# The depthwise convolution of a Mamba block, issued inside the input projection's loop

### Which function is being tuned?

```python
xn = _layernorm(x, ln_g, ln_b)
xz = xn @ W_in
xh, z = (xz[..., :D_INNER], xz[..., D_INNER:])
xc = jax.nn.silu(_causal_depthwise_conv(xh, conv_w, conv_b))
dbc = xc @ W_x
dt = jax.nn.softplus(dbc[..., :DT_RANK] @ W_dt + b_dt)
...
y = _selective_scan(dt, Bm, Cm, xc, A) + D * xc
y = y * jax.nn.silu(z)
out = y @ W_out
```

### What was edited?

The body of the convolution loop becomes a function `conv_dt(dt)`, unchanged, and is issued within the projection's loop: after the projection of `ot` for `ot` from 2 to 17 comes `conv_dt(ot - 2)`. The separate loop is gone.

```diff
+        psdc = [pf[4], pf[5], pb[0][:].bitcast(F32), pb[1][:].bitcast(F32)]
+
+        def conv_dt(dt):
+            xc = xcs[dt % 2]
+            p.dma(xc[:, 3:2051], xh_s[b, dt], q="qs")
+            c0 = fA[0] if dt % 2 == 0 else fA[2]
+            c1 = fA[1] if dt % 2 == 0 else fA[0]
+            p.memset(xc[:, 0:3], 0, eng="g")
+            p.ts(c0[:], xc[:, 3:2051], cw[:, dt * 4 + 3: dt * 4 + 4], MULT,
+                 s2=cb[:, dt:dt + 1], op1=ADD)
+            p.stt(c1[:], xc[:, 2:2050], cw[:, dt * 4 + 2: dt * 4 + 3], c0[:], MULT, ADD)
+            p.stt(c0[:], xc[:, 1:2049], cw[:, dt * 4 + 1: dt * 4 + 2], c1[:], MULT, ADD)
+            p.stt(c1[:], xc[:, 0:2048], cw[:, dt * 4 + 0: dt * 4 + 1], c0[:], MULT, ADD)
+            p.act(xc[:, 3:2051], c1[:], AF.Silu)
+            p.dma(xc_s[b, dt], xc[:, 3:2051], q="qg")
+            for c in range(4):
+                p.mm(psdc[c][0:96, :], Wx_sb[:, dt * 96:(dt + 1) * 96],
+                     xc[:, 3 + c * 512: 3 + (c + 1) * 512],
+                     start=(dt == 0), stop=(dt == 15), commit=(c == 3))
+
         for ot in range(32):
             wo = 8 * (ot % 2)
...
                         p.act(zt, p.pw[tc // 2][:], AF.Identity)
                         p.dma(z_s[b, ot - 16, :, (tc - 1) * 512:(tc + 1) * 512], zt, q="qg")
-
-        psdc = [pf[4], pf[5], pb[0][:].bitcast(F32), pb[1][:].bitcast(F32)]
-        for dt in range(16):
-            xc = xcs[dt % 2]
...
+            if 2 <= ot <= 17:
+                conv_dt(ot - 2)
```

### Where does the old version spend its time?

How to read it: one execution, slowest core, us unless ns; L and a number is a source line. 1 busy time by engine, 2 the same in 40 slices (tenths; PEclk the granted TensorE clock), 3 DMA queues, 4 the chain that set the end, 5 groups by cost and what they waited for, 6 DMA issues and landing times.

```text
span 14083.1 us, 82971 instructions; the slowest of 8 cores (14020.2 to 14083.1 us)
## 1 busy us (share of the span) xinstructions
PE 6033.3 (43%) x20544; PEld 2057.0 (15%) x20544; DVE 5855.2 (42%) x5323; ACT 3865.3 (27%) x5078; POOL 692.1 (5%) x902
## 2 busy tenths in 40 slices
PE   0656654666636865862432222223343222222324
PEld 0211111211113322320110000001111000000111
DVE  1210013200031122122038999992204899999222
ACT  0035531055522212213113332222311333222223
POOL 1000000000000000000001110100000111100000
PEclk9765666656667777885765555556676555555767
DMA  1100002000011111112121011103212101100322
GB/s 28 29 6 0 0 30 67 24 0 0 0 69 55 43 63 66 47 56 74 55 71 53 27 37 41 36 27 117 67 55 72 53 24 49 35 30 31 115 90 78
DMA packets 301283, 640.92 MB, mean 46 GB/s; under 512 B 43281, under 2 KB 158226, under 8 KB 300818
## 3 DMA queue, kind: packets, MB, share of 16 engines
q1 hardware_dynamic: 239282, 425.41, 9.4%
q0 software_dynamic: 61536, 210.21, 3.9%
HBM read 459.05 MB, written 176.42 MB: 45 GB/s over the span
## 4 chain that ended last, share of the span: by engine, by line
PE 28%; DVE 22%; issue 21%; DMA 14%; ACT 14%; DVEq 1%; ACTq 0%; POOL 0%; SPq 0%; POOLq 0%
PE pw L175 14%; PE pnx L175 8%; DVE fB L193 8%; DMA fB<-W_in 7%; ACT eS L187 5%; DVE fB L213 4%; PE pb L180 3%; DVE fA L207 2%; PE pb L175 2%; DVE ln_bst L246 2%; DMA wst<-w_qkv 2%; ACT fA L187 2%; DMA fA<-W_out 1%; ACT at L187 1%; DVE fB L236 1%
## 5 line engine op out<-in xcount | busy, mean ns | idle before, releaser
L175 PE MATMUL pnx<-fB,idn_sb 128*128 128x512 bf16 x1024 | 518.0, 609 | 3158.9 <-DVE fB L193 3158.9
L213 DVE TENSOR_TENSOR_SCAN fB<-fA,fB 128x2048 bf16<-128x2048 bf16 x384 | 1699.2, 4425 | 46.0 <-ACT fA L187 5.2
L187 ACT ACTIVATE eS<-pw,cc_sb 128x1024 bf16<-128x1024 f32 x1024 | 1084.3, 1110 | 1494.8 <-PE pw L175 1494.8
L187 ACT ACTIVATE fA<-fA,A_sb 128x2048 bf16<-128x2048 bf16 x384 | 767.9, 2000 | 2355.9 <-DVE fB L213 2331.5
L175 PE MATMUL pw<-qT,kT 64*128 64x512 bf16 x2048 | 771.7, 595 | 668.7 <-ACT eS L187 668.7
L236 DVE CAST avs<-pnx 64x512 bf16<-64x512 f32 x128 | 86.9, 679 | 2017.9 <-PE pnx L175 2017.9
L193 DVE TENSOR_TENSOR fB<-fB,bfC 128x2048 bf16<-128x2048 bf16 x512 | 817.8, 1597 | 135.6 <-PE pb L175 135.6
L175 PE MATMUL pw<-bfB,fB 128*128 128x512 bf16 x2048 | 597.4, 464 | 632.4 <-DVE fB L236 632.4
L175 PE MATMUL pw<-xnT,wqb 128*128 128x512 bf16 x1536 | 537.5, 490 | 280.7 <-DVE wqb L236 279.8
L175 PE MATMUL pnx<-eS,vtok 128*65 128x512 bf16 x2048 | 594.3, 462 | 35.5 <-POOL vtok L261 35.5
L175 PEld LDWEIGHTS pnx<-fB,idn_sb 128*128 128x128 bf16 x1024 | 69.8, 104 | 3608.2 <-issue 3608.2
(11 more groups left out here) (154 smaller groups left out, 8115.0 us busy)
## 6 DMA issues: line engine op xcount, KB each, us to landing
xt<-x SPq DMA_DIRECT2D x64, 512.0 KB, 3.5
xt<-x1s SPq DMA_DIRECT2D x64, 512.0 KB, 3.4
fA<-x2s SPq DMA_DIRECT2D x64, 512.0 KB, 3.8
fB<-W_in SPq DMA_DIRECT2D x512, 64.0 KB, 1.8
xcs<-xc_s SPq DMA_DIRECT2D x64, 512.0 KB, 3.3
wst<-w_qkv SPq DMA_DIRECT2D x384, 64.0 KB, 1.9
wif<-w_gate SPq DMA_DIRECT2D x48, 512.0 KB, 3.5
wif<-w_up SPq DMA_DIRECT2D x48, 512.0 KB, 4.7
```

Of the source, the lines that this page charges most:

```text
L175: inst = self.nc.tensor.matmul(out, lhsT, rhs, start=start, stop=stop, **kw)
L187: inst = self.nc.scalar.activation(out, in_, func, bias=bias, scale=scale, accum_out=accum_out)
L213: inst = self.nc.vector.tensor_tensor_scan(out, d0, d1, initial, MULT, ADD)
```

### How long did it take before?

| what | value |
|---|---|
| time, median of 2 runs | 14121.32 us (14071.69 to 14170.94) |
| profiled execution: time, span | 14085.73 us, 14083.1 us |
| busy share PE / DVE / ACT / POOL | 43% / 42% / 27% / 5% |
| PE busy and granted clock, 6571 to 7206 us (projection, batch 0) | 294.8 us, 0.70 |
| DVE busy in the same stretch | 66.6 us |
| DVE idle before the W_in casts, ended by the W_in loads, whole run | 1103.9 us in 510 waits |
| input projection, batch 0 | 6571.3 us (first W_in load) to 7205.8 us (last cast) |

### What did the forecast say?

Serial W_in load-and-cast was taken to bound the projection. Sixteen steps, 17.8 us longer each, add 285 us a batch against 199 removed: 86 a batch, 172 for both, on 14,121 giving 14,290 us, range 14,170 to 14,420.

### What happened to the run time?

Change in run time: +1.5%.

| | kernel before | changed kernel |
|---|---|---|
| median of all runs | 14131.23 us (10 runs) | 14316.43 us (11 runs) |
| ratio to before, 95% interval | | 1.0149 [1.0116, 1.0182] |
| span of the profiled execution | 14083.1 us | 14285.1 us |
| first W_in load to first eviction of dbc, batch 0 | 6571.3 to 7416.4: 845.1 us | 6574.1 to 7517.4: 943.3 us |
| the same, batch 1 | 10079.3 to 10925.1: 845.8 us | 10180.5 to 11120.0: 939.5 us |

The kernel got slower by 1.5%. The direction was the one forecast, and the size close to it: 172 us more and 14,290 us were forecast; the ratio gives 211 us more, the two medians 185 us and the spans of the two profiled executions 202 us. The stretch that the change touches grew by 98.2 us in batch 0 and by 93.7 us in batch 1, 192 us together.

A forecast was written before the change was run, and what follows sets the result against it.

The forecast's parts named there:

- a serial chain of load and cast: Input projection: load a W_in block, cast on DVE, load the next; 19.65 us per ot, matmuls beside it 9.5 us.
- What was removed: Separate convolution stage behind the projection: the change takes out about 199 us a batch, 197.4 us being the stage itself.
- the three terms of a step: One ot's projection plus one convolution, 16 a batch: memset wait, convolution and remaining casts add to about 37.5 us.
- Wait for the memset: After an ot's last cast, DVE waits 12.4 us for GpSimd's memset of xc, behind the store of xh_s.
- Convolution on DVE: DVE's four convolution operations, placed between the casts of two ot, add 8.7 us a step.
- The rest of the W_in chain: After the convolution: the already loaded cast, then seven load-and-cast rounds of 2.2 to 2.4 us, 16 us.
- The step that the new one replaces: Projection of one ot in the kernel before: 19.7 us from eighth cast to eighth cast, so 17.8 us added.
- Longer matmuls at a low clock after longer idling: PE in the changed kernel: matmuls may run longer, lifting the range's upper end; no separate size given.
- The other side: DVE reaches the convolution without waiting for matmuls: 12 us less a step, about 13,930 us; no separate chance given.

### Why was the prediction right?

**The cause.** The changed kernel is slower because DVE, which runs its instructions in order, stands idle for some 12 us in each of the 32 steps (198.3 us in the sixteen of batch 0, 12.4 us each, and 193.3 us in batch 1), waiting for a memset of three columns, and the W_in casts of the next tile stand behind it. The memset takes 0.12 us, but GpSimd has the store of xh_s just ahead of it, and that waits for the 32 matmuls of the tile and their eviction. With the memset issued ahead of that store, and the order of PE, DVE and ACT as it was, the wait fell to 2.3 us, the step from 37.6 to 27.9 us, and the kernel from 1.0149 to 0.9888 [0.9818, 0.9958] of the time before. So this one wait decides the sign: the same overlap is 1.1% faster without it and 1.5% slower with it.

**What bounds the stage.** The prediction said a serial chain of load and cast bounds the projection, with the matmuls beside it. That held. With two W_in buffers that don't count as overlapping, the changed kernel fell to 0.9699 of the time before, the casts behind a convolution took 8.7 us, not 16.9, and the tiles without a convolution took 10.5 us each, against 19.1 us in the kernel before. There the load of the next block began only after the cast of this one (cast from 6801.45 to 6801.68 us, next load issued at 6801.76 us), although the code has two buffers, because both were slices of columns of one tile and the helper compares spans of flat addresses.

**What was removed.** 199 us a batch were forecast, and 199.6 us went: the distance from the last W_in cast to dbc fell from 210.8 to 11.2 us. The forecast gave a source for 197.4 us of it, the convolution stage itself, and none for the rest.

**What was added, the three terms of a step.** Wait for the memset: 12.4 us forecast, 198.3 / 16 = 12.4 measured. Convolution on DVE: 8.7 us forecast, and 8.6 us in the trace (6816.42 to 6825.06). The rest of the W_in chain: 16 us forecast, 16.7 us in the step shown. The step was forecast at 37.5 us and took 37.6 us on average. The three terms as written add up to 37.1 us, not 37.5, and the last of them was 0.7 us short, so the step came out closer than its terms did, which is luck. Leaving out two taps, 4.8 us of DVE work, took 5.2 us off a step (0.4 us of it from a shorter wait), so the convolution lies in the chain in full and isn't hidden under a load or a matmul.

**The term that was a little off.** The step that the new one replaces was put at 19.7 us, from a single tile in which one load took 1.3 us longer than the others. Over the whole projection of batch 0 the last cast of a tile came every (7205.6 - 6612.6) / 31 = 19.1 us. So a step grew by 18.5 us, not 17.8, and a batch by 16 x 18.5 - 199.6 = 96 us, not 86; the trace has 98.2 us in batch 0 and 93.7 us in batch 1. Both batches together, 192 us, account for 20 of the 30 us between the forecast of 172 us and the 202 us of the spans; the other 10 us lie outside the touched stretch and have no cause shown.

**What was feared and did not come.** Longer matmuls at a low clock after longer idling were to lift the upper end. The mean granted clock of the stretch did fall, from 0.72 (6671.2 to 6967.3 us, kernel before) to 0.59 (6665 to 7267 us, changed kernel), with the longer idle times in it. But PE's busy time for the 512 matmuls of the same sixteen tiles only went from 150.2 to 154.0 us, 0.24 us a tile. Before the change they already started after 8.5 to 11.2 us of idle time, now after 11.7 to 12.9 us, and that changed little.

**The other side.** Faster was held to need a convolution that doesn't wait for the matmuls, for about 200 us less than before. Moving the memset produced that case. Against the kernel before, the touched stretch got shorter by 845.1 - 788.9 = 56 us in batch 0 and by 845.8 - 787.3 = 58 us in batch 1, 115 us, not the 200 of the forecast: there was still a wait of 2.3 us for the load of xc, and a step was 27.9 us, where 12 us less would have given 25.5.

**How much the overlap itself is worth.** Little, while the W_in chain is serial. The kernel before, unchanged but for its memset on DVE, took 0.9851 of its time: there the memset had stood behind the store of xc_s, and one tile of the convolution stage fell from 12.3 to 10.0 us. In the touched stretch the overlap without the wait is ahead of that by 5 to 6 us a batch, by the medians of the eight cores (790.2 to 795.6 us and 789.4 to 795.1 us), and the ratios, 0.9888 and 0.9851, show no gain at all. Both the W_in casts and the convolution are on DVE, and a cast that can't be made holds up the next load, so DVE's 8.7 us are added to the chain and not hidden in it.

Nor is the 0.9699 of the kernel with two independent W_in buffers a gain of the overlap. In that run a tile without convolution took 10.5 us and a step 29.4 us, so sixteen steps add some 16 x 18.9 = 302 us to a batch, against the 199.6 us that the change removed. By this estimate the kernel before with the same buffers would be faster still, by about 100 us a batch. That kernel wasn't run, and neither was the overlap with both the buffers and the moved memset; whether the overlap pays in that form stays open.

The Trainium skill, Perfetto Trace Analysis, § Optimization Strategy, says that interleaving regimes with different contended engines may improve performance. The trace bears out the premise (DVE was busy for 66.6 of 635 us in the projection, and for 8.4 of 12 us in the first tile of the convolution stage) but not the gain: this interleaving was 1.5% slower, and with the memset moved it was, by the ratios, no faster than the kernel before with its memset repaired, since what the projection had to spare was time between dependent casts. The Trainium skill, DMA: Bandwidth & Descriptors, § Anatomy of one DMA, says that a semaphore wait of a DMA takes place on the issuing sequencer, before dispatch. The trace agrees: the memset came 0.5 us behind the issue of the store (6815.60 and 6816.12) and 12.3 us behind the last cast, though the load of xc was issued before that cast (6802.54 and 6803.78).

### What carries over to other kernels?

Before work of one stage is put into the loop of another, write down for each engine the instructions that will stand ahead of each piece, DMA issues and memsets too, and what those wait for: an instruction of 0.1 us behind a store that waits for matmuls brings the matmuls with it. A short operation on a queue that issues stores is best put ahead of the store, or on the engine that needs it. Time an engine has to spare in a chain of dependent small steps isn't free for work of 9 us: a cast that comes late delays all loads behind it, as the 5.2 us for 4.8 us of DVE work show. It is better to make the loads run ahead of the casts first (that alone took the changed kernel from 1.0149 to 0.9699), and look in the trace whether two buffers really give two loads under way.

### What did the runs show that was not expected?

The same program ahead of the touched stretch took quite different times. These are the W_in loads of batch 0 and 1 by tile (first and last start), in the run with two W_in buffers, the changed kernel, and the run with two taps fewer:

```profile
L270 SPq DMA_DIRECT2D wst<-W_in x512: 327/328/870, 6512.1 to 10496.2; - x171
```

```profile
L270 SPq DMA_DIRECT2D fB<-W_in x512: 327/328/434, 6574.1 to 11106.4; - x171
```

```profile
L270 SPq DMA_DIRECT2D fB<-W_in x512: 327/328/432, 6649.1 to 11027.1; - x171
```

No instruction ahead of the first such load differs between them, and yet it came at 6512.1, 6574.1 and 6649.1 us. Ordered by that start, the mean granted clock of the core over the first 6500 us was 0.71, 0.70 and 0.68. It isn't only a matter of executions: in the same execution of the kernel with two taps fewer, another core started its first load 147 us sooner,

```profile
L270 SPq DMA_DIRECT2D fB<-W_in x512: 327/328/433, 6502.2 to 10871.8; - x171
```

at a mean granted clock of 0.636 over its span, against 0.621. What set the clocks apart isn't shown. The 137 us between the first and the last of the three runs are two thirds of the effect of the change, which is why the stretches above are measured from the first W_in load and not from the span's start, and why the spans of single profiles from different executions are weak evidence for an effect of 1%.
